# One product for cross values and their sums, the causal mask of the turned scores moved to GpSimd, and new planner weights

## The chip, the core and the metric

The program runs on one core of one Trainium2 chip. The metric is device microseconds of one launch. The kernel before took 906.2 us (median of three runs, 906.15 to 910.28). The engines are named as in the profile: PE is TensorE (PEld its weight loads), DVE is VectorE, ACT is ScalarE, POOL is GpSimd, SP is SyncE, whose queue issues most of the DMAs.

## The reference

Four fused layers work on x of 4 batches x 256 tokens x 256 channels, all in f32. Layers 0 and 3 are cross attention of 16 heads of 64 channels to a 256 x 128 context, each followed by a GELU feed-forward. Layer 2 is a memory fusion. The change lies in layer 1, which has a causal self attention (16 heads of 16 channels, rotary positions, two experts chosen by token) and then a cross attention to the context (16 heads of 8 channels):

```python
def sdpa(q, k, v, causal):
    scores = jnp.einsum('bhqd,bhkd->bhqk', q * scale, k)
    if causal:
        mask = jnp.tril(jnp.ones((q.shape[-2], k.shape[-2]), dtype=bool))
        scores = jnp.where(mask, scores, jnp.finfo(jnp.float32).min)
    p = jax.nn.softmax(scores.astype(jnp.float32), axis=-1).astype(q.dtype)
    return jnp.einsum('bhqk,bhkd->bhqd', p, v)
...
ctx = sdpa(q, k, v, causal=True)
attn_out = jnp.where(vm, ctx @ v_dense, ctx @ l_dense)
hidden_states = residual + attn_out
...
cctx = sdpa(cq, ck, cv, causal=False)
hidden_states = hidden_states + cctx @ cdense_w
```

## The kernel before, in words

**Staging.** The four batches go in two rounds of two; the batches of a round hold the two buffer slots (x0/x1, h0/h1, ...), and their stages overlap. In a round, phase 0 is layer 0's attention, 6 its feed-forward, 1 the self attention, 2 the cross attention, 5 the gated MLP of layer 1, 3 the memory fusion, 4 and 10 layer 3. So whatever is said of "a round" happens twice, and of "a batch" four times.

**Order of work.** A planner (`schedule`, not an engine) runs before the program is written. It takes one cost per step and engine from the table `WORK`, the dependences from `needs`, fixed ranks, and the number of free PSUM banks, and writes an order of steps for each engine. Every engine then runs its own list strictly in that order and waits on semaphores where a step needs another engine's result. So a step that must wait holds up everything behind it on its engine. There are 8 PSUM banks; a step of PE takes a bank that an earlier reader has drained.

**Self and cross attention.** Heads go in quads (four heads), and their 32-row or 32-column pieces share PE's array. A quad passes these steps:

- `scores` (L962): queries by keys, one bank a head. DVE reads them for each query's maximum (L1573 with the causal mask in self, L1551 in cross) and writes it as an extra channel of the queries.
- `again` (through `turn`, L1079): PE turns the queries with that channel, ACT copies them.
- `flipped` (L986): keys by queries, the scores turned, with the maximum already taken off. In self, a further product (L996, `causal_half` by `ident_half`, bf16) adds the causal mask to the two square blocks on the diagonal, one product a head. ACT takes the exponentials into `probsT` (L1376), an array of 8 head buffers.
- `values` (`values`, L1046): the exponentials times the values (`vs`, `vc`) into columns 0 to 255 of a bank `O`, and, as a product of its own, times a block of ones into columns 256 to 511, which gives the sums of the softmax. In self two quads share a bank, in cross all four do.
- When the bank is whole, DVE takes the reciprocal of the 256 columns of sums (L1606) and multiplies (L1608 to L1612). `out` (L1070) then multiplies by the dense weights, DVE adds to x, takes the statistics, POOL the root (L1418, `rstd`), DVE normalizes (L1535) and PE turns the result (`hT`, L1119) for the next stage.

**POOL** holds the roots, the DMA starts of the late weights, and memsets of padded arrays: `vc`, `vs`, `k_tok` after phase 0 (L1430 to L1437), `q_tok` after phase 6 (L1443), and `qc_tmp` when the last turned self scores of the batch are done (L1446), since it lies over the keys.

Of the kernel before, what the change touches and what calls it, by code (L numbers as in the profile page):

```python
# [8 lines left out]
BF16 = mybir.dt.bfloat16  # L9
# [38 lines left out]
    ("scores", "x"): [("PE", .88), ("DVE", .72)], ("scores", "self"): [("PE", .88), ("DVE", .56)],  # L48
    ("scores", "cross"): [("PE", .85), ("DVE", .56)], "again": [("PE", .288), ("ACT", .45)],
    ("flipped", "self"): [("PE", .92), ("ACT", .42)], ("flipped", "cross"): [("PE", .9), ("ACT", .5)],  # L50
    ("probs", "x"): [("ACT", 1)], ("divide", "x"): [("DVE", .75)], ("probsT", "x"): [("PE", .48), ("any", .55)],
    ("values", "x"): [("PE", 1.85), ("DVE", .7)], ("values", "self"): [("PE", 1.3), ("DVE", 3)],
    ("values", "cross"): [("PE", 1.75), ("DVE", 2.2)], "ctxT": [("PE", .175), ("ACT", .4)], "masks": [("DVE", 1.6)],
    "pos": [("DVE", 2.5)], "rot": [("PE", .7), ("DVE", .3)], "begin": [("POOL", 9)],
    "stats": [("DVE", .88), ("POOL", .72)], "norm": [("DVE", .38)], "kproj": [("PE", .9), ("ACT", .6)],
    "vproj": [("PE", .95), ("ACT", .6)], "qproj": [("PE", 1.76), ("ACT", .6)],
    "ff1": [("PE", 1.76), ("ACT", .65, "gelu")], "qk": [("PE", 3.75)], "rotary": [("DVE", 2.4)],
    "zero": [("POOL", 1.2)], "zeroq": [("POOL", 1.4)], "halves": [("POOL", 1)], "v": [("PE", 1.76), ("ACT", .7)],
    "stackT": [("PE", .624), ("ACT", .6)], "ckv": [("PE", .9)], "ksplit": [("DVE", 2.4)], "cq": [("PE", .9)],
    "qsplit": [("DVE", .78)], "memw": [("PE", .3), ("ACT", .4)], "gmem": [("PE", .9), ("ACT", .4)],  # L60
    "mq": [("PE", .9), ("ACT", .42)], "mdivide": [("DVE", .9)], "mctx": [("PE", .63)],
    "mscores": [("PE", .99), ("DVE", .75), ("ACT", 1.05)], "mprobsT": [("PE", .48), ("ACT", .6)],
    "mvalues": [("PE", .9), ("ACT", .42)], "mgate": [("PE", 1.69), ("DVE", .75), ("ACT", .66, "sigmoid")],
    "fuse": [("DVE", 2.9), ("POOL", .75)], "fused": [("DVE", .45)],
    "gateup": [("PE", 2.8), ("ACT", .42, "silu"), ("DVE", 1.2)], "down": [("PE", 2.4), ("DVE", .43)],
    "ff2": [("PE", 1.76), ("DVE", .43)], "out": [("PE", 1.76), ("DVE", .387)],
    ("out", 2): [("PE", .45), ("DVE", .301)], "gateup tail": [("PE", 1.8), ("ACT", .42, "silu"), ("DVE", .96)],
    ("hT", 1): [("PE", .25), ("DVE", 1.9)], ("hT", 5): [("PE", .25), ("DVE", 1.71)],
# [26 lines left out]
def streams(b):  # L95
# [9 lines left out]
    main += r("out", 2, 2) + r("hT", 5, 2) + r("gateup", 5, MT) + r("down", 5, 4)  # L105
# [12 lines left out]
def vector_only(b):  # L118
# [5 lines left out]
    return steps + ([("pos", 1, 0, 0), ("halves", 1, 0, 0)] if b == 0 else [])  # L124
# [16 lines left out]
def needs(st):  # L141
# [57 lines left out]
    elif kind == "flipped":  # L199
        n("again", p, i // 4)  # L200
        if (p, b) == (1, 0):
            n("halves", 1, 0)
    elif kind == "values":
# [4 lines left out]
        if what == "self":  # L208
            n("v", 1, 0)
            n("v", 1, 1)  # L210
        elif what == "cross":
            n("ksplit", 2, 0)
    elif kind == "out":
        for u in range(2 if what == "x" and i < 1 else 4):
            n("values", p, u)
# [76 lines left out]
    elif kind == "rot":  # L292
# [6 lines left out]
         "rot": 40.0, "memw": 60.0, "pos": 30.0, "halves": 40.0}  # L299
# [9 lines left out]
SLACK, HELD = 0.1, 5  # L309

CHAINS = {"hT", "mscores", "mprobsT", "mvalues", "mgate", "mctx", "mq", "cq", "stackT", "again", "out"}
# [15 lines left out]
def schedule():  # L327
# [39 lines left out]
    while True:  # L367
# [62 lines left out]
        for e in queue:  # L430
            got = []
            for st, part, t in queue[e]:
                kind, p, b, i = st
                n = xno.get(("scores", p, b, i)) if kind in ("scores", "probs", "divide") else None
                if kind in ("probsT", "flipped"):
                    n = head[("scores", p, b, i)]
# [12 lines left out]
                elif kind in ("probsT", "flipped"):  # L449
# [79 lines left out]
        else:  # L529
# [7 lines left out]
            if st[0] in ("probsT", "flipped"):  # L537
# [1247 lines left out]
```

## Time and profile before

| | |
|---|---|
| median of 3 runs | 906.2 us |
| the profiled execution | 906.99 us |
| its span, first to last instruction | 905.0 us |
| PE busy | 864.5 us (96%) |
| DVE, ACT, POOL busy | 526.5, 429.1, 64.9 us |
| mean granted clock of PE | 0.989 |

All rows come from the profiled execution; what lies around the span is 2 us. A row of a timeline gives start, duration, engine, line, operation, and how many instructions are merged in it; an f32 product is recorded as two instructions, a transpose and a bf16 product as one. PE's products are pipelined, so the time that a step takes on PE is read from the start of its row to the start of the next row, and the durations overlap. A bracket shows the idle time before a row and what ended it. The clock column is 1.00 at 2.4 GHz and 0.50 at 1.2 GHz.

### The profile page before, as it was taken

What the parts mean: (1) busy time and instruction counts of PE and PEld (TensorE: products, weight loads), DVE (VectorE), ACT (ScalarE), POOL (GpSimd) and SP (SyncE); (2) the same over time, 40 slices, a digit from 0 to 9 for tenths busy, and PEclk for the clock granted to TensorE, in tenths of its full rate; (3) what the DMA queues carried; (4) which work ended last, traced back from release to release, by engine and by line L of the source; (5) the groups of instructions that cost most, each with busy time, mean ns of one, the idle gap of its engine ahead of it and who ended that gap; (6) DMA issues with size and microseconds to landing.
All of it is one profiled execution on the core that took longest, in us unless ns stands there. A gap on an engine that the chain in (4) does not pass through costs nothing.

```text
span 905.0 us, 16754 instructions
## 1 busy us (share of the span) xinstructions
PE 864.5 (96%) x6150; PEld 650.5 (72%) x6150; DVE 526.5 (58%) x1935; ACT 429.1 (47%) x1073; POOL 64.9 (7%) x105
## 2 busy tenths in 40 slices
PE   6999999989899999999999999999898999999998
PEld 4678767655577887677877776766565788776777
DVE  2957744656554359586356766465556345576761
ACT  3848524232442537666157673332343524567541
POOL 2210010100000000000000100100000000000000
PEclk9999999998999999999999999999889999999999
DMA  8500210500000002002230002113000000020000
GB/s 276 179 1 1 95 44 4 188 2 1 2 1 1 7 1 94 7 9 94 78 117 1 1 1 94 47 56 133 2 1 3 1 1 1 1 94 1 1 1 24
DMA packets 23247, 37.68 MB, mean 42 GB/s; under 512 B 2400, under 2 KB 17328, under 8 KB 23168
## 3 DMA queue, kind: packets, MB, share of 16 engines
q1 hardware_dynamic: 20656, 29.97, 9.9%
q0 software_dynamic: 912, 3.51, 1.1%
q10 hardware_dynamic: 1600, 3.15, 1.0%
q8 instruction: 50, 0.82, 0.4%
q14 instruction: 29, 0.24, 0.1%
HBM read 35.57 MB, written 1.05 MB: 40 GB/s over the span
## 4 chain that ended last, share of the span: by engine, by line
PE 88%; DVE 5%; ACT 3%; issue 2%; DMA 1%; SPq 0%; ACTq 0%; DVEq 0%
PE bank L1057 33%; PE bank L1070 18%; PE bank L962 9%; PE bank L1034 6%; PE bank L1007 6%; PE bank L1046 6%; PE bank L986 3%; PE bank L1079 3%; PE bank L1119 2%; DVE unread L1573 2%; PE bank L1158 1%; DVE qc_tmp L1551 1%; ACT probs L1358 1%; DMA x<-x 1%; PE bank L996 1%
## 5 line engine op out<-in xcount | busy, mean ns | idle before, releaser
L1358 ACT ACTIVATE probs<-masked,negmax 128x256 f32<-128x256 f32 x256 | 127.0, 499 | 38.0 <-DVE negmax L1573 34.0
L1573 DVE CUSTOM_DVE_ANT_0 masked<-bank,media 128x256 f32<-128x256 f32 x256 | 96.0, 421 | 30.7 <-PE bank L962 17.6
L1591 DVE TENSOR_SCALAR probs<-probs,rsum 128x256 f32<-128x256 f32 x256 | 79.8, 354 | 4.6
L1418 POOL TENSOR_TENSOR rstd<-ms,half 128x1 f32<-128x1 f32 (+1 forms) x60 | 34.9, 581 | 609.8 <-DVE ms L1480 424.7
L1376 ACT ACTIVATE probsT<-bank 128x512 f32<-128x512 f32 (+1 forms) x128 | 60.4, 553 | 33.4 <-PE bank L996 19.5
L1057 PE MATMUL bank<-hT,w_gu 128*128 128x256 f32 x320 | 72.5, 382 | 1.4 <-DVE hT L1545 1.4
L1007 PE MATMUL bank<-ident,probs 128*128 128x128 f32 x512 | 71.0, 276 | 1.9 <-ACT ctxT L1265 1.4
L1007 PEld LDWEIGHTS bank<-ident,probs 128*128 128x128 f32 x512 | 57.9, 140 | 20.0 <-issue 14.1
L1057 PEld LDWEIGHTS bank<-hT,w_gu 128*128 128x128 f32 x320 | 60.0, 190 | 12.7 <-issue 2.9
L962 PE MATMUL bank<-kT,qT 64*128 64x256 f32 x512 | 67.2, 394 | 0.0
L1265 ACT ACTIVATE probsT<-bank 128x512 f32<-128x512 f32 x80 | 45.3, 590 | 43.8 <-PE bank L1007 43.8
L1057 PE MATMUL bank<-hT,w_q 128*128 128x256 f32 x256 | 60.8, 383 | 2.3 <-ACT hT L1293 2.3
L1034 PE MATMUL bank<-probsT,v 128*64 128x256 f32 x512 | 61.9, 385 | 0.5 <-issue 0.2
L1057 PE MATMUL bank<-hT,w 128*128 128x256 f32 x256 | 59.5, 382 | 1.4 <-ACT hT L1293 1.4
L1070 PE MATMUL bank<-w,g_act 128*128 128x256 f32 x256 | 58.9, 382 | 0.0
L1070 PE MATMUL bank<-w_o,qT 128*128 128x256 f32 x256 | 58.2, 380 | 0.0
L962 PEld LDWEIGHTS bank<-kT,qT 64*128 64x128 f32 x512 | 45.8, 186 | 16.5 <-issue 9.7
L1057 PEld LDWEIGHTS bank<-hT,w_q 128*128 128x128 f32 x256 | 47.3, 190 | 13.9 <-issue 5.7
L1623 DVE SCALAR_TENSOR_TENSOR x<-bank,gates,x 128x256 f32<-128x256 f32 x32 | 15.5, 484 | 68.7 <-PE bank L1070 68.7
L1057 PEld LDWEIGHTS bank<-hT,w 128*128 128x128 f32 x256 | 47.1, 190 | 8.9 <-ACT hT L1293 2.0
L1070 PEld LDWEIGHTS bank<-w,g_act 128*128 128x128 f32 x256 | 47.6, 190 | 8.1 <-issue 2.2
L1070 PEld LDWEIGHTS bank<-w_o,qT 128*128 128x128 f32 x256 | 47.6, 190 | 6.9 <-issue 1.0
(173 smaller groups left out, 1402.3 us busy)
## 6 DMA issues: line engine op xcount, KB each, us to landing
w<-L_W SPq DMA_DIRECT2D x8, 1024.0 KB, 6.4
w_kv<-L_Wkv SPq DMA_DIRECT2D x6, 512.0 KB, 4.5
w_q<-L_Wq SPq DMA_DIRECT2D x3, 1024.0 KB, 7.3
w_o<-L_Wo SPq DMA_DIRECT2D x3, 1024.0 KB, 5.5
w_gu<-L_v_gate SPq DMA_DIRECT2D x2, 688.0 KB, 4.1
w_gu<-L_l_gate SPq DMA_DIRECT2D x2, 688.0 KB, 5.4
w_gu<-L_v_up SPq DMA_DIRECT2D x2, 688.0 KB, 7.0
w_gu<-L_l_up SPq DMA_DIRECT2D x2, 688.0 KB, 8.5
```

The source lines that it names most:

```text
L962: last = mm(bank_of(key)[:, t * T:t * T + n], q[r:r + rows, j, tok(t)], k[r:r + rows, j, 0:n], start=True, stop=True, tile_position=(r, 0))
L1007: last = tr(bank_of(key)[:, at:at + P], probs[:, m % PROBS, t, k * P:(k + 1) * P], ident[:, :])
L1034: last = mm(O[XD * (a % 2):XD * (a % 2) + XD, T * (a // 2):T * (a // 2) + T], v[s][:, k, hd * XD:(hd + 1) * XD], pt[:, k * T:(k + 1) * T], ...
L1046: last = mm(O[32 * a:32 * a + 32, at + q0:at + T], columns, pt[:, k * T:k * T + T - q0], start=opens and k == 0 and at == 0, stop=closes a ...
L1057: last = mm(bank_of(key)[0:rows, cols], stationary, moving, start=(n == 0), stop=(n == len(terms) - 1))
L1070: last = mm(bank_of(key)[:, 0:D], tiles[:, tok(t)], weights, start=(n == 0), stop=(n == len(terms) - 1))
L1265: return nc.scalar.activation(dst, src, ACT.Copy, scale=scale)
L1358: last = nc.scalar.activation(probs[:, m % PROBS, t, :], masked[:, m % MASKED, t, :], ACT.Exp, bias=negmax[:, m % SMALL, t:t + 1], scale=-1.0,
L1376: nc.scalar.activation(probsT[:, n % PTS, 0:cols], src[:, 0:cols], ACT.Exp, scale=sign).then_inc(free, 1)
L1418: nc.gpsimd.tensor_tensor(rstd[:, s, rows], ms[:, s, rows], half[:, rows], ALU.pow).then_inc(rstd_ready, 1)
L1573: last = nc.vector.tensor_tensor_reduce(out=less, in0=bank_of(step)[:, t * T:t * T + cols], in1=mask, scale=1.0, scalar=BIG, op0=ALU.add, ...
L1591: last = ts(p_t, p_t, rsum[:, m % SMALL, t:t + 1], None, ALU.mult)
```

## The change

Three things are changed.

1. **Cross values and sums in one product.** A head of cross has 8 channels of a 32-column piece, so the piece has room for ones. `vc` now holds, for the even and odd head of a pair, 8 columns of values and 16 columns further 8 columns of ones, with zeros at the other head's places; two quads add into one half of the bank, the other two into the other half. The product with `ones` is gone in cross (it stays in self). Since sums and values now stand in different partitions, the division moves: ACT copies the whole bank to `h` (128x512), PE turns it to tokens by channels (`readT`, four transposes), DVE takes the reciprocal of 32 sums per token and multiplies (`hT`, second half), PE turns it back (`backT`, two transposes), ACT copies, and `out` of phase 2 reads that.
2. **Causal mask on the exponentials.** The L996 products and their bf16 arrays are gone. ACT takes the exponentials of the unmasked turned scores, and POOL then sets the entries above the diagonal to zero in `probsT` with `affine_select` (two blocks of 128 x 128 a head, so 256 elements per partition). The value products of self wait for POOL (`cut_ready`) and no longer for ACT.
3. **Planner.** New weights for many steps, the three new steps, and `HELD` 6 for 5 (banks that scores and turned scores may hold).

On PE:

```diff
-                        if t == TT - 1 and phase == 2:
+                        if t == TT - 1:
                             last.then_inc(filled[unit[key][0]], 1)
-                if phase == 1:
...
-                        mm(corners, causal_half[:, :], ident_half[:, :, :],
-                           start=False, stop=True).then_inc(filled[unit[key][0]], 1)
...
-                for hd in four:
-                    wait_drained(pe, ("probsT" if kind == "x" else "flipped", phase, b, hd))
+                if kind == "self":
+                    pe.wait_ge(cut_ready, max(nth["POOL", ("flipped", phase, b, hd)] for hd in four))
...
-                    for at in (0, T):
+                    for at in (0, T) if kind == "self" else (n // 2 * T,):
...
+                                if kind == "cross":
+                                    columns = vc[s][:, k, head_of(phase, four[a]), :]
+                                else:
+                                    columns = ones[:, n % 2, :] if at else vs[s][:, k, head_of(phase, four[a]), :]
...
+                elif kind == "readT":
+                    wait_drained(pe, ("O", 2, b, 0))
+                    turn(step, [h[s][:, g, tok(t)] for g in range(2) for t in range(TT)])
+                elif kind == "backT":
+                    wait_drained(pe, ("readT", 2, b, 0))
+                    turn(step, [hT[s][:, 1, 1, tok(t)] for t in range(TT)])
```

On ACT:

```diff
+                elif kind == "values":
+                    act.wait_ge(values_done, nth["PE", step])
+                    copy(h[s][:, :, :], bank_of(key)[:, :].rearrange("p (g q) -> p g q", g=2)).then_inc(drained[unit[key][0]], 1)
+                elif kind == "backT":
+                    copy(hT[s][:, 1, 0, :], src[:, 0:T]).then_inc(free, 1)
```

On POOL:

```diff
+                elif kind == "flipped":
+                    wait_drained(pool, step)
+                    squares = probsT[:, head_no[phase, b, i] % PTS, :].rearrange("p (t c q) -> p t c q", t=TT, c=2)[:, :, 0, :]
+                    nc.gpsimd.affine_select(out=squares, in_=squares, pattern=[[0, TT], [1, P]], compare_op=ALU.is_ge,
+                                            fill=0.0, base=0, channel_multiplier=-1).then_inc(cut_ready, 1)
+                    pool.wait_ge(cut_ready, nth["POOL", step])
```

On DVE:

```diff
+                elif kind == "readT":
+                    then(nc.vector.reciprocal(crsum[:, s, :, :], turned[:, :, 1, :, 0]))
+                    for g in range(2):
+                        last = tt(read[:, :, g, :, :], turned[:, eight, 0, :, :],
+                                  crsum[:, s, eight, :].unsqueeze(3).to_broadcast([P, 8, 2, CD]), ALU.mult)
```

And two lines of the planner's tables:

```diff
-    ("scores", "cross"): [("PE", .85), ("DVE", .56)], "again": [("PE", .288), ("ACT", .45)],
+    ("scores", "cross"): [("PE", .85), ("DVE", .56)], "again": [("PE", .32), ("ACT", .36)],
...
-SLACK, HELD = 0.1, 5
+SLACK, HELD = 0.1, 6
```

The memset of `vc` (1024 columns, one instruction) becomes four strided ones that also write the ones (256 and 128 elements per partition, twice each).

Of the whole program's instructions, these counts change: on PE, 64 mask products go, 128 of the products with `ones` go (192 to 64 of those 256 columns wide), 24 transposes come (16 of `h`, 8 of `hT`); on DVE, 4 of 12 reciprocals of 128x256 and 4 products go, 4 small reciprocals and 8 small products come; on ACT, 8 copies come and 4 of 38 table loads go; on POOL, 64 selects come.

The new weights move instructions on every engine. Three places follow; `_105`, `_106`, `_109`, `_131`, `_107`, `_108` in before, and `_103`, `_104`, `_107`, `_129`, `_105`, `_106` in after, are the second slot's qs, ks, vs, qc_tmp, qc, kc.

PE, self attention of the second slot, before: the turned scores of two quads, each with its mask products, and the first value product.

```order
L986 MATMUL bank<-qs_105,ks_106 128x256 x4
L986 MATMUL bank<-qs_105,ks_106 128x128 x4
L996 MATMUL bank<-ident_half,causal_half 128x2x128 x4
L1079 MATMUL bank<-ident,q_tok_124 128x128 x2
L986 MATMUL bank<-qs_105,ks_106 128x256 x4
L986 MATMUL bank<-qs_105,ks_106 128x128 x4
L996 MATMUL bank<-ident_half,causal_half 128x2x128 x4
L1046 MATMUL bank<-probsT,vs_109 32x256 x4
L1046 MATMUL bank<-probsT,vs_109 32x128 x4
```

The same place after.

```order
L989 MATMUL bank<-qs_103,ks_104 128x256 x4
L989 MATMUL bank<-qs_103,ks_104 128x128 x4
L1080 MATMUL bank<-ident,q_tok_122 128x128 x2
L989 MATMUL bank<-qs_103,ks_104 128x256 x4
L989 MATMUL bank<-qs_103,ks_104 128x128 x4
L965 MATMUL bank<-ks_104,qs_103 128x128 x4
L965 MATMUL bank<-ks_104,qs_103 128x256 x4
L1047 MATMUL bank<-probsT,vs_107 32x256 x4
L1047 MATMUL bank<-probsT,vs_107 32x128 x4
```

The mask rows are gone, and the last quad's scores stand ahead of the first value products, where before they came after three turned quads and two value products.

POOL in the self attention of both slots, before: memsets and roots.

```order
L1443 MEMSET q_tok_124 128x1024
L1418 TENSOR_TENSOR rstd<-ms,half 128x1
L1446 MEMSET qc_tmp_130 128x1024
L1418 TENSOR_TENSOR rstd<-ms,half 128x1 x2
L1446 MEMSET qc_tmp_131 128x1024
```

The same place after, with the selects of 16 heads of the first slot and then 16 of the second.

```order
L1472 AFFINE_SELECT probsT<-probsT 128x2x128 x3
L1463 MEMSET q_tok_122 128x1024
L1432 TENSOR_TENSOR rstd<-ms,half 128x1
L1472 AFFINE_SELECT probsT<-probsT 128x2x128 x9
L1466 MEMSET qc_tmp_128 128x1024
L1472 AFFINE_SELECT probsT<-probsT 128x2x128 x4
L1432 TENSOR_TENSOR rstd<-ms,half 128x1 x2
L1472 AFFINE_SELECT probsT<-probsT 128x2x128 x11
L1466 MEMSET qc_tmp_129 128x1024
L1472 AFFINE_SELECT probsT<-probsT 128x2x128 x5
```

The selects stand between roots and memsets: a select behind a memset waits for what the memset waits for (the last turned self scores, for `qc_tmp`), and a root behind selects waits for their exponentials.

PE where the first slot's cross attention ends, before (`vc_93`, `hT_81` are the first slot's).

```order
L1046 MATMUL bank<-probsT,vc_93 32x256 x8
L1046 MATMUL bank<-probsT,ones 32x256 x8
L986 MATMUL bank<-qc_107,kc_108 128x256 x8
L1079 MATMUL bank<-ident,qc_tmp_131 128x128 x2
L986 MATMUL bank<-qc_107,kc_108 128x256 x8
L1070 MATMUL bank<-w_cdense,hT_81 128x256 x2
```

The same place after (`vc_91`, `h_78`, `hT_79` are the first slot's).

```order
L1047 MATMUL bank<-probsT,vc_91 32x256 x8
L965 MATMUL bank<-kc_106,qc_105 128x256 x8
L1080 MATMUL bank<-ident,h_78 128x128 x4
L1080 MATMUL bank<-ident,qc_tmp_129 128x128 x2
L989 MATMUL bank<-qc_105,kc_106 128x256 x8
L1080 MATMUL bank<-ident,hT_79 128x128 x2
L1080 MATMUL bank<-ident,qc_tmp_129 128x128 x2
L1071 MATMUL bank<-w_cdense,hT_79 128x256 x2
L989 MATMUL bank<-qc_105,kc_106 128x256 x8
```

The turn there (`h_78`) and back (`hT_79`) stand between steps of the second slot's quads, one or two steps behind what each of them waits for.

## Rows read from the trace of the kernel before

**Rows 1.** Page: busy times (share of span, instructions), and the chain's shares.
```profile
PE 864.5 (96%) x6150; PEld 650.5 (72%) x6150; DVE 526.5 (58%) x1935; ACT 429.1 (47%) x1073; POOL 64.9 (7%) x105
...
PE 88%; DVE 5%; ACT 3%; issue 2%; DMA 1%; SPq 0%; ACTq 0%; DVEq 0%
```
**Rows 2.** Windows: length, PE, PEld, DVE, ACT, POOL busy (count), clock, DMA, GB/s.
```profile
200.00:250.00 50.00, 44.32 (x558) 28.52 (x549) 28.83 (x65) 19.77 (x44) 2.09 (x3) 0.93 0.01 2
...
300.00:350.00 50.00, 50.00 (x263) 40.30 (x262) 26.45 (x99) 26.41 (x64) 1.91 (x3) 1.00 0.01 3
```
**Rows 3.** Lines by form, PE: busy us, mean ns, idle before.
```profile
L1046 PE MATMUL bank<-probsT,ones 128*32 128x256 f32 x384 | 26.8, 381 | 0.0
...
L996 PE MATMUL bank<-ident_half,causal_half 128*128 128x256 bf16 x64 | 11.0, 301 | 0.0
```
**Rows 4.** Timeline of PE, first round: start, us, then the instructions.
```profile
178.04 0.60 PE L1079 MATMUL bank<-ident,k_tok 128*128 128x128 f32 x4
178.47 3.62 PE L1070 MATMUL bank<-w_dense,hT 128*128 128x256 f32 x16
...
195.65 0.41 PE L1079 MATMUL bank<-ident,q_tok 128*128 128x128 f32 x2 [0.95 <-DVE q_tok L1573]
...
198.24 0.94 PE L986 MATMUL bank<-qs,ks 32*128 32x256 f32 x16
199.11 0.61 PE L996 MATMUL bank<-ident_half,causal_half 128*128 128x256 bf16 x4
199.65 0.86 PE L1046 MATMUL bank<-probsT,vs 128*32 128x256 f32 x16
...
201.08 0.94 PE L986 MATMUL bank<-qs,ks 32*128 32x256 f32 x16
...
237.09 1.05 PE L1046 MATMUL bank<-probsT,ones 128*32 128x256 f32 x16
238.06 1.15 PE L962 MATMUL bank<-kc,qc 32*128 32x256 f32 x16
```
**Rows 5.** Lines by form, DVE and ACT.
```profile
L1551 DVE TENSOR_REDUCE qc_tmp<-bank 128x2 f32<-128x512 f32 x64 | 40.1, 685 | 19.1 <-PE bank L962 19.1
...
L1606 DVE RECIPROCAL h<-bank 128x256 f32<-128x256 f32 x12 | 21.1, 1756 | 27.3 <-PE bank L1046 27.3
...
L1265 ACT ACTIVATE v<-bank 128x512 f32<-128x512 f32 x32 | 19.0, 595 | 14.6 <-PE bank L1057 14.5
```
**Rows 6.** Timeline of ACT: the exponentials of one self quad.
```profile
164.21 1.64 ACT L1376 ACTIVATE probsT<-bank 128x384 f32<-128x384 f32 x4 [1.24 <-PE bank L996]
```
**Rows 7.** Lines by form, POOL.
```profile
L1418 POOL TENSOR_TENSOR rstd<-ms,half 128x1 f32<-128x1 f32 x56 | 32.1, 573 | 452.1 <-DVE ms L1480 267.0 <-DVE ms L1483 185.0
...
L1430 POOL MEMSET vc<- 128x1024 f32 x4 | 3.8, 954 | 118.9 <-PE bank L1034 118.9
...
L1425 POOL MEMSET acts<- 32x256 f32 x4 | 1.2, 303 | 0.2
...
L1452 POOL CAST ident_half<-ident 128x128 bf16<-128x128 f32 x2 | 0.7, 352 | 0.0
```
**Rows 8.** Waits of PE: total us, times, longest.
```profile
PE bank L1079 <- DVE q_tok L1573: 9.2, 9, 1.8
...
PE bank L986 <- ACT qc L1265: 3.0, 6, 0.6
...
PE bank L1079 <- DVE qc_tmp L1551: 2.1, 4, 0.8
```
**Rows 9.** Window of the second round in which the clock was low.
```profile
640.00:645.00 5.00, 5.00 (x47) 3.60 (x46) 1.46 (x11) 2.55 (x7) 0.00 (x0) 0.57 0.00 0
```
**Rows 10.** Timeline of PE, second round: the steps of Rows 4 at 195.65 and 199.65.
```profile
639.35 0.66 PE L1079 MATMUL bank<-ident,q_tok 128*128 128x128 f32 x2 [0.22 <-DVE q_tok L1573]
...
644.97 0.86 PE L1046 MATMUL bank<-probsT,vs 128*32 128x256 f32 x16
```

More of the change, by code:

```diff
@@ L51 @@
+    ("flipped", "self"): [("PE", .82), ("ACT", .42), ("POOL", .45)], ("flipped", "cross"): [("PE", .9), ("ACT", .5)],
     ("probs", "x"): [("ACT", 1)], ("divide", "x"): [("DVE", .75)], ("probsT", "x"): [("PE", .48), ("any", .55)],
[L52 to L54 removed]
@@ L55 @@
[L55 to L59, printed above, removed]
@@ L60 @@
-    "qsplit": [("DVE", .78)], "memw": [("PE", .3), ("ACT", .4)], "gmem": [("PE", .9), ("ACT", .4)],
-    "mq": [("PE", .9), ("ACT", .42)], "mdivide": [("DVE", .9)], "mctx": [("PE", .63)],
+    ("values", "x"): [("PE", 1.85), ("DVE", .7)], ("values", "self"): [("PE", 1.56), ("DVE", 3)],
+    ("values", "cross"): [("PE", .88), ("ACT", .65)], "readT": [("PE", .5), ("DVE", .75)],
+    "backT": [("PE", .25), ("ACT", .4)], "ctxT": [("PE", .25), ("ACT", .4)], "masks": [("DVE", 1.76)],
+    "pos": [("DVE", 2.5)], "rot": [("PE", .7), ("DVE", .3)], "stats": [("DVE", 1.04), ("POOL", .72)],
@@ L212, in needs @@
             n("ksplit", 2, 0)
+    elif kind == "readT":
+        n("values", 2, 3)
+    elif kind == "backT":
+        n("readT", 2, 0)
     elif kind == "out":
-        for u in range(2 if what == "x" and i < 1 else 4):
-            n("values", p, u)
+        if p == 2:
+            n("backT", 2, 0)
+        else:
+            for u in range(2 if what == "x" and i < 1 else 4):
+                n("values", p, u)
         if p == 0 and old:
@@ L434, in schedule @@
                 n = xno.get(("scores", p, b, i)) if kind in ("scores", "probs", "divide") else None
-                if kind in ("probsT", "flipped"):
+                if kind in ("probsT", "flipped") and part == 1:
                     n = head[("scores", p, b, i)]
@@ L448, in schedule @@
                         continue
-                elif kind in ("probsT", "flipped"):
+                elif kind in ("probsT", "flipped") and part == 1:
                     if n != turn["copy"]:
@@ L536, in schedule @@
             order[e].append((st, part))
-            if st[0] in ("probsT", "flipped"):
+            if st[0] in ("probsT", "flipped") and part == 1:
                 turn["copy"] += 1
@@ L1429, in _ @@
                     if i == 0:
-                        nc.gpsimd.memset(vc[s][:, :, :, :], 0.0).then_inc(vc_zeroed, 1)
+                        pairs = vc[s].rearrange("p t (m c) (u d) -> p (t m) c u d", c=2, u=2)
+                        for c in range(2):
+                            other, own = (slice(CD, 2 * CD), slice(0, CD))[::1 - 2 * c]
+                            nc.gpsimd.memset(pairs[:, :, c, :, other], 0.0)
+                            last = nc.gpsimd.memset(pairs[:, :, c, 1, own], 1.0)
+                        last.then_inc(vc_zeroed, 1)
                         pool.wait_ge(vc_zeroed, b + 1)
```

82 lines of the change are left out of this document (40 added, 42 removed).

## The prediction

> **What bounds the kernel now.** I read the page first: PE is busy for 864.5 of 905 us, and the chain that ended last lies on PE for 88% of the span [rows 1]. So the program is a line of PE work, and a change is worth what it takes out of that line, less the new waits. The windows show where the line has holes: from 300 to 350 us PE is busy without a break, from 200 to 250 us, in self and cross attention, it is busy for 44.3 of 50 us at a granted clock of 0.93 [rows 2]. The second round repeats that stretch some 445 us later. The change acts in just these two stretches, so I then read PE's timeline there, for the time from step to step [rows 4], the costs of the other engines [rows 5 to 7], and what PE waited for [rows 8].
>
> **The change, part by part.** All sums are made on the profiled execution (906.99 us; the median is 0.8 us lower, and I subtract that at the end).
>
> *Mask products removed.* A quad's four mask products take PE from 199.11 to 199.65, 0.54 us [rows 4]. 4 batches x 4 quads make 16 x 0.54 = 8.6 us. The group's busy time is 11.0 us [rows 3], which counts overlap and some products at the lower clock; it is the upper end.
>
> *Cross products with ones removed.* One takes PE from 237.09 to 238.06, 0.97 us [rows 4]. There are 4 x 4 = 16 of them: 15.5 us. By the group, 256 of its 384 records belong to cross, 17.9 of 26.8 us [rows 3], again the upper end. The values beside them keep their 32 columns and their cost.
>
> *Turns added.* Four transposes take PE from 178.04 to 178.47, 0.43 us [rows 4]. 24 of them: 2.6 us.
>
> PE's line becomes 8.6 + 15.5 - 2.6 = 21.5 us shorter. Upper end: 11.0 + 17.9 - 2.6 = 26.3 us.
>
> *Off the line.* VectorE loses four reciprocals of 1.756 us [rows 5] and gains small ones; ScalarE gains per batch one copy of 128x512, 0.6 us [rows 5], and a shorter one. VectorE (526.5) and ScalarE (429.1) are far from full [rows 1], so I cost their sums at nothing, and only their delays count, below. ScalarE's four table loads fewer I also cost at nothing. The four strided memsets of `vc` write 768 elements in place of 1024, early, with a whole feed-forward before PE needs the array: nothing.
>
> *The select, and the wait that it brings.* No row has a select. Nearest rows of GpSimd: a memset over 256 elements 0.303 us, over 1024 elements 0.954, so 0.85 ns per element; a cast that reads and writes 128 elements 0.352; and a root on a single element 0.573, nearly all of it fixed cost [rows 7]. Lower end for 256 elements: 0.30, the memset, which reads nothing. Upper end: the root's fixed cost and two casts, 0.573 + 2 x 0.352 = 1.28. The cast is nearest, since it reads and writes as a select does: 0.352 + 128 x 0.85 ns = 0.46; I take 0.5.
>
> The Trainium skill (GPSIMD Engine Reference, Elementwise — side-by-side cycle accounting) puts GpSimd's elementwise work at about 2.6 cycles per element at 1.2 GHz, two and a half times the pace of the memset rows. Estimated by that page, 256 elements are 0.55 us, with the memset's 0.09 of fixed cost 0.64, and the sum below would end 5 us higher, near 894; the memset rows show 1.0 cycle, but they read nothing.
>
> Count from the end of a quad's turned scores in the second slot. PE then turns the next quad's queries (two transposes, half of 0.43), makes their turned scores (198.24 to 199.11, 0.87 [rows 4]) and the last quad's scores (about as much), so it reaches the first value product 2.0 us later. The exponentials come one per 0.41 us (1.64 for four, [rows 6]), the first is done at about 0.7. With selects of 0.5 GpSimd is the slower of the two, and quad one is cut at 0.7 + 4 x 0.5 = 2.7, so PE waits 0.7. The next value product comes 1.43 us later (199.65 to 201.08 [rows 4]), at 4.1, and needs the eighth select, 4.7: 0.6. Quads three and four are covered by two quads of cross scores in between, about 1.1 us each (238.06 [rows 4]). In the first slot `ff2`, `qk` and `v` of the other slot cover the selects, but the fourth select stands behind a memset and a root that wait for `ff2`: some 0.3. Together 1.6 per round, 3.2 us.
>
> Before, the masks lay in the same place, so the exponentials now start half a microsecond earlier; that is in the 0.7.
>
> *The path through readT.* At the end of the first slot's cross attention PE's turn waits for ScalarE's copy of the bank, 0.6 us [rows 5]; its turn back for VectorE's three small instructions, which I bound by the one reciprocal of 1.756 that they replace [rows 5]; the dense product for the copy back, under 0.6. Between them stand PE steps of about 1.1 us, the second slot's cross scores and turned scores, so the path itself costs little. But VectorE's four maxima per quad take up to 4 x 0.685 = 2.7 us [rows 5], and PE has 0.97 us less per quad with which to cover them. So PE's waits for the maxima and for the copied queries, 2.1 and 3.0 us over the program [rows 8], will grow. Lower end: nothing. Upper end: all 15.5 us that the sums leave, which is a rival below. I take 4 us, not quite as much again as the 5.1 that they are now, because PE, with about 3.3 us per quad left, stays the longer of the two. For the second slot the same path lies beside the first slot's MLP, and costs nothing.
>
> *Self attention of the second slot.* There PE waits for VectorE's maxima: 9.2 us over the program, up to 1.8 at once [rows 8]. In before, VectorE runs out of scores, because the last quad's come behind three turned quads and two value products. In the new order they come ahead of the first value product. Against this, a product with `w_qkv` that covered VectorE's norm of the first slot now stands ahead of the dense products, and the cover is gone. From all 9.2 us won to as much lost is possible; I take a third won, 3 us.
>
> *The rest.* The new weights move instructions in phases 0, 4 and the feed-forwards too, where PE has next to no holes (50.0 of 50 [rows 2]); little can be won, some lost. I take 0, and 4 us to each side.
>
> Sum: -21.5 + 3.2 + 4 - 3 = -17.3. 906.99 - 17.3 = 889.7, on the median 889.
>
> **The rivals.**
>
> *GpSimd paces self attention; slower.* The same count with a dearer select: at 0.9 us quad one is cut at 4.3 (wait 2.3), quad two at 7.9 (2.2); the last quad's selects, behind the memset of `qc_tmp` that waits for the last turned scores, come 2.0 late; the first slot waits 2.3. That is 8.8 per round, 17.6 in place of 3.2: 903. At 1.28 it is some 15.7 per round, 31.4: 917. Without its waits the sum is 20.5 us of gain; on the line between the two prices that is used up at 0.98 us a select, the point from which it decides. For it: the root's 0.573 for one element shows how dear an instruction of this engine can be. Against it: the cast does 128 elements in 0.352, fixed cost and all [rows 7].
>
> *The removed work opens holes.* If self and cross attention are tied to VectorE's and ScalarE's chain rather than to PE, the 21.5 us return as waits for `q_tok`, `qc` and `qc_tmp`. For it: PE already waits there, and the chain scores, maxima, turn, copy, turned scores, exponentials is unchanged. Against it: from 200 to 250 us VectorE is busy for 28.8 and ScalarE for 19.8 of 50 [rows 2]. If half comes back, 906.2 - 10.7 + 3.2 = 899.
>
> *The clock lapses more.* In the second round the clock was 0.57 from 640 to 645 us [rows 9], after a stretch with holes. The same steps took 4.00 us in the first round (195.65 to 199.65 [rows 4]) and 5.62 there (639.35 to 644.97 [rows 10]): 1.6 us a lapse. A thinner PE in cross attention could bring one or two more per round: 2 to 6 us, 891 to 895. Or the shorter holes in the second slot's self attention save those that are there now.
>
> **How the numbers follow.** What a measurement of this kernel can tell from no change is 0.5%, 4.5 us: faster means under 901.7, slower over 910.7. My forecast with a select under 0.65 us and PE as the bound has 0.62: its own range is 878 (the upper ends of what PE loses, no new wait) to 897. Holes that eat half: 0.12, nine in ten of it faster. More lapses: 0.06, faster. A select between 0.65 and 0.98 us, ending between 893 and 906: 0.12, three quarters faster. Above 0.98, up to 917: 0.08, two thirds slower by the bound. Faster: 0.62 x 0.97 + 0.11 + 0.06 + 0.09 = 0.86; the new order elsewhere is unread, and I take 0.84. Same 0.10, slower 0.06. The range for 8 in 10 is 878 to 902.
>
> **What would show it.** Right: PE's busy time near 843 us, no group of the mask, 128 records of products with ones in cross gone; selects near 0.5 us, with few PE waits on them; the stretch from the first self scores to the MLP about 9 us shorter per round, and the phases outside it as long as now. Wrong: selects of 0.9 us or more, and PE waiting on POOL's `probsT` by more than 10 us; waits on `qc`, `qc_tmp` and `h`/`hT` of `readT` that sum to more than 10 us over today's; a stretch outside layer 1 that is 4 us longer.

## The result, and the profile after

The changed kernel takes 869.1 us (median of 4 runs, 868.97 to 869.78); the kernel before took 907.0 beside it (4 runs). The ratio is 0.959, with a 95% interval of 0.956 to 0.961. Faster was right, the size was not: the time lies 20 us below the forecast of 889 and 9 us below the low end of the range.

The page of the changed kernel, its busy times, PE's row of 40 slices, the clock's row, and the chain's shares:

```profile
PE 839.0 (97%) x5854; PEld 640.0 (74%) x5854; DVE 520.9 (60%) x1939; ACT 424.9 (49%) x1077; POOL 90.5 (10%) x178
...
PE   6999999999899999999999999999998999999998
...
PEclk9999999999999999999999999999999999999999
...
PE 84%; DVE 7%; ACT 4%; issue 2%; DMA 1%; POOL 1%; SPq 0%; ACTq 0%; POOLq 0%; DVEq 0%
```

Against [rows 1], PE is busy for 25.5 us less, and the span went from 905.0 to 867.7, 37.3 less. So 11.8 us of the gain are not work that left PE but idle time of PE that is gone (905.0 - 864.5 = 40.5 before, 867.7 - 839.0 = 28.7 now). The windows of [rows 2] again, of the changed kernel:

```profile
200.00:250.00 50.00, 45.83 (x495) 31.45 (x491) 33.71 (x75) 21.84 (x45) 5.57 (x12) 1.00 0.01 1
300.00:350.00 50.00, 50.00 (x299) 40.92 (x299) 31.06 (x110) 24.78 (x61) 2.60 (x4) 1.00 0.15 48
```

The thing to see is the clock, the first column behind POOL's: 0.93 in [rows 2], 1.00 here. In the clock's row of the page every slice is at 90% or more here; in the kernel before three slices were not:

```profile
PEclk9999999998999999999999999999889999999999
```

The groups that answer to [rows 3] and [rows 7], of the changed kernel: the ones (now in self only), the turns of `readT` and `backT`, and the select.

```profile
L1047 PE MATMUL bank<-probsT,ones 128*32 128x256 f32 (+1 forms) x256 | 13.3, 326 | 0.0
...
L1080 PE MATMUL bank<-ident,hT 128*128 128x128 f32 x24 | 4.0, 277 | 0.0
...
L1080 PE MATMUL bank<-ident,h 128*128 128x128 f32 x16 | 2.5, 280 | 0.0
```

```profile
L1472 POOL TENSOR_SCALAR_AFFINE_SELECT probsT<-probsT 128x256 f32<-128x256 f32 x64 | 27.4, 428 | 35.9 <-ACT probsT L1390 32.4
```

And PE's waits, against [rows 8] (total us, times, longest):

```profile
PE bank L989 <- ACT qc L1272: 2.5, 6, 0.5
PE bank L1080 <- DVE qc_tmp L1572: 2.3, 4, 0.8
...
PE bank L1080 <- DVE q_tok L1594: 0.8, 2, 0.4
...
PE bank L1047 <- POOL probsT L1472: 0.3, 2, 0.2
```

The wait for `q_tok` fell from 9.2 to 0.8 us, that for GpSimd's cut is 0.3. Another one that the prediction had not looked at is gone altogether (that for VectorE's `hT` rose from 1.4 to 2.8 us), this of the kernel before:

```profile
PE bank L1057 <- ACT hT L1293: 5.5, 6, 1.2
```

**Where the second slot's holes went.** PE's timeline of the kernel before, from the first slot's turns to the second slot's first turned scores:

```profile
185.36 0.60 PE L1119 MATMUL bank<-ident,h 128*128 128x128 f32 x4
186.89 1.16 PE L1057 MATMUL bank<-w_cq,hT 128*128 128x128 f32 x8 [0.93 <-ACT hT L1293]
...
189.93 1.70 PE L962 MATMUL bank<-ks,qs 32*128 32x128 f32 x32
193.43 0.41 PE L1079 MATMUL bank<-ident,q_tok 128*128 128x128 f32 x2 [1.80 <-DVE q_tok L1573]
193.77 0.94 PE L962 MATMUL bank<-ks,qs 32*128 32x128 f32 x16
```

The same place in the changed kernel:

```profile
182.44 0.94 PE L965 MATMUL bank<-ks,qs 32*128 32x128 f32 x16 [0.94 <-ACT ks L1272]
183.31 0.66 PE L1120 MATMUL bank<-ident,h 128*128 128x128 f32 x4
183.90 1.09 PE L965 MATMUL bank<-ks,qs 32*128 32x128 f32 x16
184.91 1.16 PE L1058 MATMUL bank<-w_cq,hT 128*128 128x128 f32 x8
185.94 0.41 PE L1080 MATMUL bank<-ident,q_tok 128*128 128x128 f32 x2
186.27 1.49 PE L965 MATMUL bank<-ks,qs 32*128 32x128 f32 x16
187.69 1.09 PE L1080 MATMUL bank<-ident,qc_tmp 128*128 128x128 f32 x8
```

Before, the first slot's turns for cross (`h`, `cq`, `qc_tmp`) stood in one block, and the self scores behind it. PE waited for ScalarE's copy in the block and for VectorE's maxima behind it. Now the two are interleaved and each covers the other's wait. For its gain the prediction had looked only at the last quad of the same slot. The lost cover for VectorE's norm that it feared did no harm: PE's waits for `h` fell from 2.9 to 1.1 us. New is the wait of 0.94 us for ScalarE's copy of the keys, once per round.

**Where the clock was low.** Windows of the kernel before, in both rounds (length, PE, PEld, DVE, ACT, POOL busy, then the clock):

```profile
195.00:200.00 5.00, 3.94 (x52) 2.78 (x56) 2.64 (x20) 2.87 (x8) 0.00 (x0) 1.00 0.01 3
...
205.00:210.00 5.00, 4.02 (x50) 2.21 (x42) 4.93 (x22) 0.00 (x0) 0.00 (x0) 1.00 0.00 0
210.00:215.00 5.00, 4.09 (x34) 3.12 (x38) 1.70 (x3) 2.41 (x6) 0.95 (x1) 0.58 0.02 3
215.00:220.00 5.00, 5.00 (x76) 2.72 (x72) 1.70 (x1) 2.06 (x4) 0.00 (x0) 0.74 0.00 0
635.00:640.00 5.00, 2.98 (x30) 1.50 (x24) 4.94 (x37) 0.38 (x1) 0.00 (x0) 0.75 0.00 0
...
655.00:660.00 5.00, 4.05 (x28) 2.69 (x32) 2.02 (x4) 1.77 (x5) 0.95 (x1) 0.50 0.02 5
660.00:665.00 5.00, 5.00 (x84) 3.04 (x84) 1.91 (x2) 2.71 (x6) 0.00 (x0) 0.86 0.00 0
```

With [rows 9] there are three such stretches. The same wait did not always bring the same clock: in the first round the waits of 1.80, 0.95 and 0.41 us between 193 and 198 us left it at 1.00, and it fell only behind a later one of 0.74; in the second round it fell right behind the wait of 1.80.

```profile
209.56 0.41 PE L1079 MATMUL bank<-ident,q_tok 128*128 128x128 f32 x2 [0.74 <-DVE q_tok L1573]
...
637.13 0.41 PE L1079 MATMUL bank<-ident,q_tok 128*128 128x128 f32 x2 [1.80 <-DVE q_tok L1573]
```

Adding (1 - clock) x 5 us over every window of 5 us of the span with a clock under 0.98 gives 10.2 us for the kernel before and 0 for the changed one. I call this sum the missing clock; it is a measure of how long PE ran at 1.2 GHz, not yet of what that cost.

The missing clock also differs between executions of one program. Over the 40 executions of the kernel before that were timed beside the experiments, the mean clock lies between 0.979 and 0.991 and the span between 910.4 and 901.5 us. A straight line through them gives 0.6 us of span for each missing microsecond, and 898 us of span with none missing. So a single profiled execution shows one draw of the clock, and a difference in missing clock between two kernels counts only where it is larger than this spread.

### The profile page after: what moved, and what is told of

Its sections match the earlier page's. It is cut to its first block, busy times and chain, and to the rows that moved or that the text cites. A ratio compares the mean times of both kernels' runs of the same rounds, so it can differ in the third digit from the quotient of the medians.

```text
span 867.7 us, 16292 instructions
## 1 busy us (share of the span) xinstructions
PE 839.0 (97%) x5854; PEld 640.0 (74%) x5854; DVE 520.9 (60%) x1939; ACT 424.9 (49%) x1077; POOL 90.5 (10%) x178
## 4 chain that ended last, share of the span: by engine, by line
PE 84%; DVE 7%; ACT 4%; issue 2%; DMA 1%; POOL 1%; SPq 0%; ACTq 0%; POOLq 0%; DVEq 0%
PE bank L1058 33%; PE bank L1071 18%; PE bank L965 9%; PE bank L1032 7%; PE bank L1002 6%; PE bank L1047 3%; DVE qc_tmp L1572 3%; PE bank L989 2%; PE bank L1080 2%; ACT probs L1365 2%; PE bank L1120 1%; PE bank L1159 1%; DVE unread L1594 1%; DMA x<-x 1%; ACT probsT L1390 1%
## 5 line engine op out<-in xcount | busy, mean ns | idle before, releaser
L1594 DVE CUSTOM_DVE_ANT_0 masked<-bank,media 128x256 f32<-128x256 f32 x256 | 96.0, 421 | 44.2 <-PE bank L965 27.6
L1002 PEld LDWEIGHTS bank<-ident,probs 128*128 128x128 f32 x512 | 58.0, 141 | 17.1 <-issue 11.8
L1058 PEld LDWEIGHTS bank<-hT,w_gu 128*128 128x128 f32 x320 | 59.8, 190 | 13.6 <-issue 3.3
L1300 ACT ACTIVATE hT<-bank,gains 128x256 f32<-128x256 f32 x40 | 19.6, 542 | 73.9 <-PE bank L1120 73.9
```

The lines of the kernel that those rows point to most:

```text
L1002: last = tr(bank_of(key)[:, at:at + P], probs[:, m % PROBS, t, k * P:(k + 1) * P], ident[:, :])
L1058: last = mm(bank_of(key)[0:rows, cols], stationary, moving, start=(n == 0), stop=(n == len(terms) - 1))
L1594: last = nc.vector.tensor_tensor_reduce(out=less, in0=bank_of(step)[:, t * T:t * T + cols], in1=mask, scale=1.0, scalar=BIG, op0=ALU.add, ...
```

## The experiments

Two theories stood against each other: A, that the excess is waits of PE which the new order closes, with the low clock that follows them; B, that the two edits are worth more than PE's line says. After the first four runs a second pair came up: C, that holes of PE bring the clock down and that this is the term which the forecast lacked; D, that the clock falls for something else and a hole costs only its own length. The table has all runs. The median is over a run's executions; the other columns are of its one profiled execution (missing clock as above, idle = span - PE busy). Ratios in the text are to executions of the kernel before beside each run, with medians of 906.2 us for new_weights, old_weights, turns_ahead and turns_behind, 909.0 for holes_filled, masks_too, cross_twice and select_twice, and 907.4 for the other four.

| kernel | median us | span | PE busy | PE idle | missing clock |
|---|---|---|---|---|---|
| before | 907.0 | 905.0 | 864.5 | 40.5 | 10.2 |
| after | 869.1 | 867.7 | 839.0 | 28.7 | 0 |
| new_weights | 891.5 | 888.5 | 859.0 | 29.5 | 3.4 |
| old_weights | 904.2 | 904.4 | 862.7 | 41.7 | 23.8 |
| turns_ahead | 882.9 | 881.1 | 844.2 | 36.9 | 10.2 |
| turns_behind | 906.9 | 910.3 | 870.5 | 39.8 | 18.7 |
| held_5 | 886.6 | 886.0 | 843.9 | 42.1 | 6.8 |
| holes_filled | 901.1 | 896.6 | 864.0 | 32.6 | 0 |
| filled_elsewhere | 914.4 | 913.3 | 873.8 | 39.5 | 12.0 |
| old_weights_filled | 891.7 | 890.1 | 856.0 | 34.1 | 0 |
| turns_ahead_filled | 878.7 | 877.5 | 846.4 | 31.1 | 0 |
| masks_too | 874.3 | 872.4 | 846.2 | 26.2 | 0 |
| cross_twice | 881.9 | 879.9 | 852.3 | 27.6 | 0 |
| select_twice | 895.5 | 893.9 | 848.1 | 45.8 | 10.2 |

**The order alone, and the edits alone.** The kernel before with the new table:

```diff
-    ("scores", "x"): [("PE", .88), ("DVE", .72)], ("scores", "self"): [("PE", .88), ("DVE", .56)],
...
+    ('scores', 'x'): [('PE', 0.792), ('DVE', 0.792)],
...
-SLACK, HELD = 0.1, 5
+SLACK, HELD = 0.1, 6
```

> The kernel before with the new weights for all steps that both kernels have, and HELD 6: the order alone, with masks, ones and the old division in place. Theory A: most of the 9.2 us of waits for q_tok, some 2 us of the waits for hT and up to 9 us of low clock go: 887 to 896. Theory B: 903 to 908.

Measured: 891.5, ratio to before 0.982 (0.978 to 0.986). The changed kernel with the old table and HELD 5 (the same diff turned round):

> The changed kernel with the planner's old weights for all steps that both kernels have, and HELD 5: the two computational edits alone. Theory A: PE's line is 21.5 us shorter, and of the waits and the clock little is won: 883 to 889. Theory B: nearly all of the gain is here, 869 to 873.

Measured: 904.2, ratio 0.996 (0.994 to 0.998), which lies in the range of neither theory. So the order alone brings 15 us, the edits alone 2 us, both together 38. Theory B falls; A is right on the order, but cannot say where the edits' work went. The instructions of the edits did leave PE, yet with the old order its busy time fell by only 1.8 us, and the clock was lower. Windows of old_weights:

```profile
165.00:170.00 5.00, 3.68 (x31) 2.18 (x33) 2.80 (x13) 2.72 (x7) 2.11 (x5) 0.63 1.04 407
195.00:200.00 5.00, 3.19 (x28) 1.71 (x27) 4.74 (x37) 0.50 (x2) 0.00 (x0) 0.70 0.02 5
200.00:205.00 5.00, 4.72 (x58) 3.54 (x62) 1.50 (x12) 3.16 (x9) 1.98 (x5) 0.61 0.00 2
...
640.00:645.00 5.00, 4.28 (x36) 2.66 (x36) 4.78 (x34) 0.77 (x3) 0.00 (x0) 0.58 0.01 3
645.00:650.00 5.00, 4.66 (x50) 3.06 (x50) 0.00 (x0) 3.55 (x9) 3.25 (x8) 0.50 0.00 0
```

Counted in the same way there are eight stretches at low clock in place of three (the expectation of old_weights_filled says seven): 23.8 us missing against 10.2. This is more than the spread between executions, since the mean clock is 0.971 to 0.981 in the ten executions of this run. The first stretch begins in the first slot's self attention, behind waits of 1.45, 0.47 and 0.85 us:

```profile
163.01 0.41 PE L1113 MATMUL bank<-ident,q_tok 128*128 128x128 f32 x2 [1.45 <-DVE q_tok L1627]
...
166.49 0.66 PE L1113 MATMUL bank<-ident,q_tok 128*128 128x128 f32 x2 [0.85 <-DVE q_tok L1627]
```

The turn of two tiles takes 0.41 us in the first of these rows and 0.66 in the second. The kernel before waited 0.26 and 1.27 us there and kept its clock.

**The order of one place.** In the changed kernel, the turns ahead of the scores again:

```diff
+            if kind == "scores" and p == 1 and b % 2 and i == 0 and (("stackT", 2, b - 1, 3), 0) not in ended:
+                continue
```

> The changed kernel, but the planner may not place the second slot's first self scores before the first slot's turns for cross attention (hT, cq, the turns of qc_tmp's keys' queries) are done; everything else keeps its place, and the last quad's scores stay ahead of the value products. Theory A (the gain beyond the forecast is holes of the second slot's self attention and the clock that fell behind them): PE waits again for hT before cq (0.93) and for the maxima of the first two quads (1.80 and 0.95), in place of the 0.94 and 0.40 there now, so 2.3 us more per round, 4.7 in all: 874; if the clock falls as it did (0.58 and 0.74 over 5 us each in the first round, 3.4 us, and as much in the second), up to 881. Theory B (the two computational edits are worth more than their place on PE's line says, the order of this place is worth nothing): 869 to 871.

Measured: 882.9, above the 881 that theory A allowed at most. So this place alone is worth 13.8 us, three times the waits that I had listed. The expected wait is back, and the clock is low soon after it:

```profile
190.77 0.41 PE L1082 MATMUL bank<-ident,q_tok 128*128 128x128 f32 x2 [1.80 <-DVE q_tok L1596]
...
195.00:200.00 5.00, 5.00 (x66) 3.25 (x62) 1.24 (x9) 3.56 (x9) 3.25 (x8) 0.56 0.00 0
```

PE's idle time grew by 8.2: besides the expected waits, PE now waits for the normalized `h` (1.21 and 0.29) and for VectorE's split queries (0.58) in each round, since the block comes earlier than its inputs. PE's busy time grew by 5.2 with the same instructions, and 10.2 us of clock are missing where none were. The converse in the kernel before, with HELD 6:

```diff
+            if (kind, p) == ("hT", 2) and b % 2 == 0 and (("scores", 1, b + 1, 0), 0) not in ended:
+                continue
```

> The kernel before, with HELD 6 and one rule in the planner: the first slot's turns for cross attention (hT, cq, stackT) come after the second slot's first self scores. Masks, ones, division and all weights as before; nearly all other steps keep their place. Theory A: the two waits for maxima (1.80, 0.95) and that for hT (0.93) shrink to some 1.3 together, 2.3 us per round, 4.7 in all: 902; if the low clock that followed them goes too (10.2 us over both rounds), down to 892. Theory B: 905 to 908.

Measured: 906.9, ratio 1.000 (0.998 to 1.003): a miss for A, inside the range of B, which old_weights had ruled out. The waits for `q_tok` did shrink, from 9.2 to 4.1 us, but the moved block had been cover for something else. Its timeline:

```profile
181.77 3.60 PE L1059 MATMUL bank<-w_qkv,hT 128*128 128x512 f32 x8
187.74 0.90 PE L1081 MATMUL bank<-ident,q_tok 128*128 128x128 f32 x4 [2.38 <-DVE k_tok L1653]
```

A new hole of 2.38 us stands where the block was, VectorE's rotary being late there. The clock shows no change: the 18.7 us of missing clock in the table are those of the slowest of ten executions (912.3 us), and the mean clock of the ten, 0.979 to 0.994, covers the range of the kernel before. One place mended by hand opened the next; the new table mends them together. HELD 5 in the changed kernel:

> The changed kernel with HELD 5: the first slot's turns still stand between the second slot's first scores, but only two quads' scores run ahead of the turned scores, and the last quad's come behind the first two value products, as in before. Theory A with C: VectorE runs out of scores once per round, some 2 to 4 us of waits, and one lapse of the clock of 3.4 us per round at most: 872 to 882. Theory that the weights alone matter: 869 to 871.

Measured: 886.6, worse than all I had allowed. The last quad's scores come behind the value products, as in before, and the wait for VectorE's maxima is longer than any for them in before:

```profile
194.43 0.86 PE L1047 MATMUL bank<-probsT,vs 128*32 128x256 f32 x16 [1.53 <-POOL probsT L1472]
...
202.31 0.41 PE L1080 MATMUL bank<-ident,q_tok 128*128 128x128 f32 x2 [3.20 <-DVE q_tok L1594]
```

The first row, a wait that the changed kernel does not have, suggests that the early scores of the last quad are also what covers GpSimd's first selects.

**Does the clock follow the holes?** In the kernel before, dead products where PE waits (and two ahead of `cq`):

```diff
+FILL = (4, 2, 1, 2)
...
+                for _ in range(FILL[j] if phase == 1 and b % 2 else 0):
+                    mm(bank_of(key)[:, 0:2 * P], ident[:, :], causal[:, :], start=True, stop=True)
                 for hd in range(4 * j, 4 * j + 4):
                     wait_drained(pe, ("scores", phase, b, hd))
```

> The kernel before, in its own order, with dead products (identity by the mask table, 128x256, into the bank that the next turn is about to overwrite) where PE waits in the second slot's self attention: two ahead of cq, and 4, 2, 1 and 2 ahead of the four quads' turns, 11 per round of about 0.43 us, against waits of 0.93, 1.80, 0.95, 0.41 and 0.74. It removes no wait of another engine and adds PE work. Theory C (the clock falls behind holes of PE, and that is the term that the forecast lacked): the three stretches at low clock, 10.2 us in the profile of before, go: 896 to 899. Theory D (the clock falls for something else, and the holes cost only their own length): 906 to 911.

Measured: 901.1, ratio 0.992 (0.989 to 0.995): more work on PE, and a shorter time, though 2 us above the range of C. The windows of before above, in this run:

```profile
205.00:210.00 5.00, 4.42 (x39) 3.07 (x40) 4.67 (x21) 0.66 (x2) 0.00 (x0) 1.00 0.01 3
210.00:215.00 5.00, 4.43 (x75) 2.86 (x78) 1.38 (x1) 3.82 (x9) 0.95 (x1) 1.00 0.00 0
...
635.00:640.00 5.00, 5.00 (x77) 3.46 (x76) 1.64 (x12) 3.88 (x10) 0.00 (x0) 1.00 0.01 3
...
655.00:660.00 5.00, 4.77 (x57) 3.20 (x52) 4.93 (x9) 0.06 (x1) 0.00 (x0) 1.00 0.02 3
```

The executions of this run with a mean clock of 1.000 have spans of 896.6 to 898.9 us, where the line through the executions of the kernel before comes to 898 with no clock missing. So the dead products cost about what they took off the waits, and the gain is the clock.

The control has the same products in layer 3's query projection:

> The kernel before with the same 11 dead products per round as in the run with the filled holes, but in layer 3's query projection, where PE has no holes. Theory C (it is the holes that count, not the amount of PE work): 22 x 0.43 = 9.5 us more and the clock falls as in before: 914 to 919. Theory D: less than 905 by any effect of more work on the clock.

Measured: 914.4, ratio 1.009 (1.006 to 1.012), 12.0 us of missing clock; the mean clock of its eight executions is 0.983 to 0.994, against 0.996 to 1.000 in the seven of holes_filled. So it is not more work anywhere that holds the clock; work in the holes does. C stands and D falls. Dead products in the same stretch, but beside the holes, were not tried. The dead work in the two kernels that had lost most:

> The run with the turns ahead of the scores (882.9, of which 10.2 us of low clock by its profile), with dead products: two ahead of cq, 4 and 2 ahead of the second slot's first two turns of queries. Theory C: the waits stay, the clock holds: 872 to 875. Theory D: 883 to 887.

> The run with the old weights (the two edits alone, 904.2), with dead products of 0.43 us where its PE waits: two ahead of cq, 3 and 2 ahead of the first slot's third and fourth turn of queries, 4, 1 and 3 ahead of the second slot's first, third and fourth; 15 per round, 6.5 us, against waits of 0.93, 1.45, 0.85, 1.80, 0.23 and 0.74. Theory C: the low clock (23.8 us in its profile, seven stretches) goes for the most part, and the edits show their worth of PE's line: 880 to 890. Theory D: 904 to 910.

Measured: 878.7 against 882.9, and 891.7 against 904.2, with no window at low clock in either. C's direction held in both, its size in neither: 878.7 and 891.7 lie above 875 and 890. The dead products do not fit the waits exactly. In turns_ahead_filled they add 16 x 0.47 = 7.5 us (eight records of four products take 1.9 us) and take away waits of PE for `q_tok` and `hT` of 3.4 and 1.9; the span fell by 3.6, so the clock gave back 5.8 of 10.2 missing. By the same count (22 products; waits shorter by 6.6 and 1.8; span shorter by 8.4) it gave back 10.3 of 10.2 in holes_filled, and in old_weights_filled (30; 7.6 and 1.8; 14.3) 19.0 of 23.8. By this count a missing microsecond of clock cost between 0.6 and 1.0 us. It compares single executions, and the one of holes_filled is the fastest of its seven; the line through the 40 executions of the kernel before, 0.6, lies at the low end.

**The price of each edit, in the new order.** Here the former mask product adds zeros to the turned self scores:

```diff
+                if phase == 1:
+                    for a in range(4):
...
+                        mm(corners, causal_half[:, :], ident_half[:, :, :],
+                           start=False, stop=True).then_inc(filled[unit[key][0]], 1)
```

> The changed kernel, with a bf16 product of zeros added to each turned self head where before the mask product stood (GpSimd cuts as now; the order is that of the changed kernel). It prices the mask term: 16 quads at 0.54 us, 8.6 us by the forecast's step: 877.7. Rival: the products fall into waits for maxima and for the cut and cost less than 4 us: under 873.

Measured: 874.3, 5.2 us more; PE's busy time is 7.2 higher, idle 2.5 lower. Between forecast and rival: some of the products do fall into waits. The cross value products made twice:

```diff
-                    for at in (0, T) if kind == "self" else (n // 2 * T,):
+                    for at, rep in ((0, 0), (T, 0)) if kind == "self" else ((n // 2 * T, 0), (n // 2 * T, 1)):
```

> The changed kernel, with each quad's cross value product made twice into the same sums (values and ones both double, so the quotient stays). It puts back as many products as the ones took: 16 at 0.97 us, 15.5 us: 884.6. Rival (cross attention is tied to VectorE's maxima and ScalarE's copies, and the removed products had been cover for those waits): the products fill the 2.3 and 2.5 us of waits for qc_tmp and qc that are there now, 880 or less.

Measured: 881.9, 12.7 us more, PE's busy time 13.3 higher. The time lies between the forecast of 884.6 and the rival's 880, but the rival's cause is not there: the waits for `qc` and `qc_tmp` are 2.5 and 2.3 with the products and without them. The select made twice:

```diff
+                                            fill=0.0, base=0, channel_multiplier=-1).then_inc(cut_once, 1)
+                    pool.wait_ge(cut_once, nth["POOL", step])
+                    nc.gpsimd.affine_select(out=squares, in_=squares, ...
                                             fill=0.0, base=0, channel_multiplier=-1).then_inc(cut_ready, 1)
```

> The changed kernel, with GpSimd's select of each head made twice (0.43 us becomes 0.86, and the second waits for the first's end). By the count in the forecast a select of 0.9 costs 8.8 us of waits per round where one of 0.5 costs 1.6; at 0.43 the profile shows 0.3 in all. Theory E (the count is right in its slope): 14 us more, 883. Theory F (the selects have more cover than counted, the first value product comes later than 2.0 us behind the turned scores): under 875.

Measured: 895.5, 26.4 more, and PE's waits:

```profile
PE bank L1048 <- POOL probsT L1476: 16.9, 14, 2.2
```

F falls. The 16.6 us of new waits are near the 14 of theory E, whose time of 883 is missed all the same: PE's busy time also grew, by 9.1 us with the same instructions, and 10.2 us of clock are missing, near the places where the select's waits now stand. The holes cost their length, and then the clock.

## Why the prediction was wrong

**The step that failed is "Self attention of the second slot"**, put at 3 us won of the 9.2 that PE waited there. 8.4 were won, and with them all of the low clock (as holes_filled shows for the same waits), which the sum had at zero; the prediction had it as a rival with the wrong sign, at 1.6 us a lapse, and named its saving in one last sentence without a price. (The 1.6 is low, too: the steps that it compares cover only part of that lapse, which has 3.4 us of missing clock in the windows from 635 to 645, and in the first round they hold a wait of 0.41 us.) The rows were there: the windows at 0.93 and 0.57 [rows 2, 9] lie behind the waits of [rows 8]. I had priced a wait by its length only.

The account of the 37.3 us of span, by measured terms: PE's idle time 11.8; the edits' work on PE 7.2 + 13.3 - 2.6 (masks_too and cross_twice; the turns as forecast, not measured apart) = 17.9; the rest of the busy time, 25.5 - 17.9 = 7.6, is put down to the clock. At 0.6 us for each of the 10.2 missing it would be 6.1, at 1.0 it would be 10.2. In the forecast these were: waits 4.2 us *longer* (3.2 + 4 - 3), work 21.5, clock 0. So the waits are 16.0 us off, the clock 7.6, and the work 3.6 the other way, which is the 20.0. Of the 16.0, 5.4 are the step named above, 4.3 the path through readT, 2.9 the wait for the select, and 3.4 other waits; with its clock the step named above is the largest, 13.0.

**PE's line.** Mechanism right, sizes too large: 8.6 for 7.2 busy and 5.2 us of time (masks), 15.5 for 13.3 and 12.7 (ones). The start-to-start time of one quad, which I multiplied, probably holds the turn into the next step too; no run shows that apart. PE's busy time of 839 is near the 843 forecast, but partly by chance, since 7.6 of it is clock.

**The select.** Its price was right, 0.428 us measured for 0.5; its wait was put too high, 3.2 us for the 0.3 measured; the slope is near what select_twice shows. Made twice, at 0.83 us a head, it was the bound that the rival described, and cost 26 us. The Trainium skill (GPSIMD Engine Reference, Elementwise — side-by-side cycle accounting) led to an estimate of 0.64 us a select, by that section's figure for two inputs, where a select has one; the measurement is a third below it.

**The path through readT.** Put at 4 us, it cost nothing: waits for `qc` and `qc_tmp` went from 5.1 to 4.8, and cross_twice shows that in the new order such products cover none of them.

**The rest.** Put at 0: outside the stretches from the first self scores to the MLP, PE's idle time went from 17.6 to 15.6 us and nothing got longer; inside, from 22.9 to 13.1. The stretches themselves are 14.6 and 15.6 us shorter (114.5 and 115.5 us before, 99.9 twice now), not 9.

**The rivals.** Holes that eat the removed work did occur, though not in this kernel: in old_weights 20 of the edits' 22 us are gone. Two of the 20 are idle time of PE (41.7 against 40.5, where the new order has 28.7 against 29.5); 18 are its busy time (1.8 us shorter against 20.0). The missing clock moved by 17.0 us (13.6 more with the edits in the old order, 3.4 less in the new); at 0.6 to 1.0 us each that explains 10 to 17 of the 18, and the rest stays open. That the removal of work from a line with holes lowers its clock is the case that the rival "the clock lapses more" describes, and it came true with the old table; with the new one the opposite half of the rival did.

What stays open: which of several small holes brings the clock down. Waits of 0.26 and 1.27 us did not (first slot of before), 1.45, 0.47 and 0.85 did (old_weights), and 1.80 did in one round of the kernel before and not in the other; the runs do not separate length, number and chance. Nor was it tried which of the table's numbers is needed; of HELD it was, and without it 17.5 us of the gain are lost (held_5).

## What to carry to other kernels

Where the profile shows windows at a low clock behind waits of a PE that is otherwise full, a wait is worth more than its length, and removing work beside such waits can give nothing until the order is mended: here the same edits gave 2 us in the old order and 22 in the new. Read the clock in short windows over the whole span before the sum is made, and in more than one execution, since it differs between them. Price such a hole at its length and, where the clock falls behind it, at half to two thirds as much again: PE's idle time of 11.8, 8.2 and 17.1 us (after, turns_ahead, select_twice) went with 7.6, 5.2 and 9.1 us of busy time. If the order cannot be changed, dead products in the hole are a test of this, and here even a gain of 0.8%.

## What was not expected of the hardware

In layer 1 of the kernel before the clock fell to 1.2 GHz (0.50 in a window) behind holes none of which is longer than 1.80 us, and it did so in one round and not in the other behind the same hole. The Trainium skill (TensorE: Matmul & The Clock Gate, A second HAM failure mode: psum-queue depth-cycling) tells of a clock that swings because PE pauses briefly and often between groups of products; these windows agree, and in holes_filled, which takes most of the pauses away, no window is low. A select of 256 f32 elements per partition takes 0.428 us on GpSimd, six in a row 2.78.
